# First cross attention projects its queries with tokens on partitions and turns them; the output of the differential attention is split into a high and a low part

## What was changed

In `l0x` (now in a function `cross_attention`, which `l1x` uses too) the queries are projected as the keys are: six matmuls of 512 columns from split x and split query weights. ACT copies them out of the bank and, after the sum of the keys' squares, squares them; PE turns them with four transposes, and ACT copies the turned queries ahead of the turned keys. One DVE reduction over eight heads sums the squares of this step's keys and of the last step's queries; one signal hands all eight sums to POOL, and one signal after POOL's two powers hands both back. The query weights are split in the first tile. In `l1a` the attended values and the output weights are split into high and low parts: twelve matmuls in place of four raw float32 ones, a DVE subtraction in each step, a split of the weights in the first tile. The layer norm's small operations in the cross attentions move to later steps.

```diff
         return {
-            "wq": Weights(two(a[:, 0:4096])),
...
-            "wo": Weights(heads(b[:, 8192:12288])),
+            "wo": Weights(heads(b[:, 8192:12288]), heads(ra(6144, 10240)), heads(rb(8192, 12288))),
...
+    def split_high(g):
+        c = slice(g * GW, (g + 1) * GW)
+        nc.scalar.activation(W["wq"].hi[:, :, c], W["wq"].raw[:, :, c], ACT.Copy)
+        nc.scalar.activation(W["wk"].hi[:, c], W["wk"].raw[:, c], ACT.Copy).then_inc(w_high.sem, 1)
...
+                def turn_qk():
+                    pe.wait_ge(*q_kept(s))
+                    if on(2):
+                        pe.wait_ge(*qT_ready(s - 1))
+                    for b in range(4):
+                        nc.tensor.transpose(PQT[:, b * P:(b + 1) * P], B.qr[:, b * P:(b + 1) * P], ident[:, :])
+                    pe.wait_ge(*k_ready(s))
+                    if g == 0:
+                        pe.wait_ge(*xT_ready(i + 1))
+                    if on(2):
+                        pe.wait_ge(*kT_ready(s - 1))
+                    for b in range(4):
+                        mm = nc.tensor.transpose(PKT[:, b * P:(b + 1) * P], B.kr[:, b * P:(b + 1) * P], ident[:, :])
+                    mm.then_inc(turned.sem, 1)
...
+                    if on(1):
+                        pe.wait_ge(*k_ready(s))
+                    product(nc, PK[:, :], [(B.cT, both(lambda w: w[:, g * GW:(g + 1) * GW], W["wk"]))]).then_inc(k_proj.sem, 1)
...
+                    product(nc, PQ[:, :], [(parts(lambda u: u[:, t * P:(t + 1) * P], B.xT),
+                                            both(lambda w: w[:, t, g * GW:(g + 1) * GW], W["wq"]))
+                                           for t in range(KT)]).then_inc(q_proj.sem, 1)
...
-                        for b in range(4):
-
-                            mm = nc.tensor.matmul(PV[:, b:b + 1], B.qsq[:, b * P:(b + 1) * P], chip.ones[:, 0:1],
-                                                  start=True, stop=True)
-                        mm.then_inc(q_ss.sem, 1)
...
+                    nc.scalar.activation(B.qT[:, h % 2, :], PQT[:, :], ACT.Copy).then_inc(qT_ready.sem, 1)
+                    nc.scalar.activation(B.kT[:, h % 2, :], PKT[:, :], ACT.Copy,
                                          scale=chip.gqk[:, 0:1]).then_inc(kT_ready.sem, 1)
...
-                        if qn:
-                            act.wait_ge(*k_proj(s + 1))
-                            if on(1):
-                                act.wait_ge(*k_ss(s))
-                            nc.scalar.activation(B.ksq[:, :], PK[:, :], ACT.Square).then_inc(k_sq.sem, 1)
-                        act.wait_ge(*q_proj(s + 1))
-                        nc.scalar.activation(B.qT[:, g % 2, :], PQ[:, :], ACT.Copy).then_inc(qT_ready.sem, 1)
-                        if qn:
-                            nc.scalar.activation(B.qsq[:, :], PQ[:, :], ACT.Square).then_inc(q_sq.sem, 1)
+                if on(0) and qn:
+                    act.wait_ge(*k_proj(s + 1))
+                    if on(1):
+                        act.wait_ge(*stat_sum(s))
+                    nc.scalar.activation(B.ksq[:, :], PK[:, :], ACT.Square).then_inc(k_sq.sem, 1)
+                    act.wait_ge(*q_proj(s + 1))
+                    nc.scalar.activation(B.qr[:, :], PQ[:, :], ACT.Copy).then_inc(q_kept.sem, 1)
+                    if on(1):
+                        act.wait_ge(*stat_sum(s + 1))
+                    nc.scalar.activation(B.qsq[:, :], PQ[:, :], ACT.Square).then_inc(q_sq.sem, 1)
...
+            def statistics(s, k_on, q_on):
+
+                if k_on:
+                    dve.wait_ge(*k_sq(s + 1))
+                if q_on:
+                    dve.wait_ge(*q_sq(s))
+                c = slice(0 if q_on else 4, 8 if k_on else 4)
+                squares = B.work[:, 2 * GW:4 * GW].rearrange("p (b k) -> p b k", b=8)
+                nc.vector.tensor_reduce(B.stat[:, c], squares[:, c, :], AX.X, ALU.add).then_inc(stat_sum.sem, 1)
+                dve.wait_ge(*stat_sum(s + 1))
+                nc.vector.tensor_scalar(B.stat_e[:, c], B.stat[:, c], 1.0 / P, LN_EPS, ALU.mult,
+                                        ALU.add).then_inc(stat_ready.sem, 1)
 
...
-                if on(1) and qn:
-                    dve.wait_ge(*q_ss(s))
-                    nc.vector.tensor_scalar(B.qe[:, 0:4], PV[:, 0:4], P * LN_EPS, None, ALU.add).then_inc(q_e.sem, 1)
...
+                if qn and (on(0) or on(1)):
+                    statistics(s, on(0), on(1))
+                if qn and on(0):
+                    dve.wait_ge(*stat_rs(s + 1))
+                    nc.vector.tensor_tensor(by_head(B.kr[:, :]), by_head(PK[:, :]),
+                                            B.stat_r[:, 4:8].unsqueeze(2).broadcast_to([P, 4, P]),
+                                            ALU.mult).then_inc(k_ready.sem, 1)
...
+                if qn and (on(0) or on(1)):
+                    pool.wait_ge(*stat_ready(s + 1))
+                    if on(0):
+                        if on(1):
+                            pool.wait_ge(*k_ready(s))
+                        last = nc.gpsimd.tensor_tensor(B.stat_r[:, 4:8], B.stat_e[:, 4:8], chip.mhalf[:, 0:4], ALU.pow)
+                    if on(1):
+                        last = nc.gpsimd.tensor_tensor(B.rqs[:, (g - 1) % 2, :], B.stat_e[:, 0:4], chip.mhalf[:, 0:4], ALU.pow)
+                    last.then_inc(stat_rs.sem, 1)
...
-        if not diff:
-            nc.scalar.activation(W["wo"].hi[:, 4 * g:4 * g + 4, :], W["wo"].raw[:, 4 * g:4 * g + 4, :], ACT.Copy)
+        nc.scalar.activation(W["wo"].hi[:, 4 * g:4 * g + 4, :], W["wo"].raw[:, 4 * g:4 * g + 4, :], ACT.Copy)
...
-        if not diff:
-            nc.vector.tensor_tensor(W["wo"].lo[:, 4 * g:4 * g + 4, :], W["wo"].raw[:, 4 * g:4 * g + 4, :],
-                                    W["wo"].hi[:, 4 * g:4 * g + 4, :].bitcast(F32), ALU.subtract)
+        nc.vector.tensor_tensor(W["wo"].lo[:, 4 * g:4 * g + 4, :], W["wo"].raw[:, 4 * g:4 * g + 4, :],
+                                W["wo"].hi[:, 4 * g:4 * g + 4, :].bitcast(F32), ALU.subtract)
...
-                    if diff:
-                        for b in range(4):
-                            mm = nc.tensor.matmul(PY[:, 0:D], B.oT32[:, h % 2, b * P:(b + 1) * P], W["wo"].raw[:, h * 4 + b, :],
-                                                  start=(h == 0 and b == 0), stop=(h == N - 1 and b == 3), skip_group_check=True)
-                    else:
-                        mm = product(nc, PY[:, 0:D], [(parts(lambda t: t[:, h % 2, b * P:(b + 1) * P], B.oT),
-                                                       both(lambda t: t[:, h * 4 + b, :], W["wo"])) for b in range(4)],
-                                     first=(h == 0), last=(h == N - 1), skip_group_check=True)
+                    mm = product(nc, PY[:, 0:D], [(parts(lambda t: t[:, h % 2, b * P:(b + 1) * P], B.oT),
+                                                   both(lambda t: t[:, h * 4 + b, :], W["wo"])) for b in range(4)],
+                                 first=(h == 0), last=(h == N - 1), skip_group_check=True)
...
-                if diff:
-                    nc.scalar.activation(B.oT32[:, (g - j) % 2, :], PO[:, :], ACT.Copy).then_inc(oT_ready.sem, 1)
-                else:
-                    nc.scalar.activation(B.oT[0][:, (g - j) % 2, :], PO[:, :], ACT.Copy).then_inc(oT_high.sem, 1)
+                nc.scalar.activation(B.oT[0][:, (g - j) % 2, :], PO[:, :], ACT.Copy).then_inc(oT_high.sem, 1)
...
+            def low_oT(s, g, j):
+                dve.wait_ge(*oT_high(s - j + 1))
+                c = (g - j) % 2
+                nc.vector.tensor_tensor(B.oT[1][:, c, :], PO[:, :], B.oT[0][:, c, :].bitcast(F32),
+                                        ALU.subtract).then_inc(oT_ready.sem, 1)
...
+                    if on(5):
+                        low_oT(s, g, 5)
...
```

More of the change, by code:

```diff
@@ L100, in weight_plan @@
         return {
-            "wq": Weights(two(a[:, 0:4096])),
+            "wq": Weights(two(a[:, 0:4096]), two(chip.over("X1", 0, 4096)), two(ra(0, 4096))),
             "wk": Weights(a[:, 4096:6144], ra(6144, 8192), ra(4096, 6144)),
@@ L239, in attention @@
     parts = lambda f, pair: (f(pair[0]), f(pair[1]))
[L240 to L245, removed]
+    PQ, PK, PQT, PKT, PS, PPT, PO, PY = chip.banks[:8]
     qn = L.qknorm
-    diff = L.name == "l1a"
-    masked = L.name == "l1x"
-    kslots = L.kcols // P
+    masked = not qn
     scale = L.scale
[L251 to L257, removed]
@@ L259, in attention @@
-    loaded = chip.loaded[L.name]
[L260 to L281, removed]
-            else:
-                last = nc.vector.tensor_tensor(low, raw, high.bitcast(F32), ALU.subtract)
-        return last
@@ L286, in attention @@
[L286 to L292, removed]
+    ident = chip.ident
+    loaded = chip.loaded[L.name]
+    n_loads = 16 * sum(w.raw is not None and k not in LATE.get(L.name, ()) for k, w in W.items())
+    G = T * N
+    by_head = lambda t: t.rearrange("p (b k) -> p b k", b=4)
```

(198 more changed lines are left out.)

565 lines of the change are left out of this document (94 added, 471 removed).

## What the kernel has to compute

```python
# l0x: 16 heads of 128; x [128, 256], ctx [128, 128] for each tile
q, k, v = x @ Wq, ctx @ Wk, ctx @ Wv             # each [128, 16, 128]
q = q * rsqrt(mean(q * q, -1) + 1e-5) * gq       # norm of each head
k = k * rsqrt(mean(k * k, -1) + 1e-5) * gk
y = softmax(q @ k.T * 128 ** -0.5) @ v @ Wo
# l1a: 16 heads of two halves of 64, rotary, windowed mask, 4 key/value heads
a = softmax(q1 @ k1.T + mask) - lam * softmax(q2 @ k2.T + mask)
a = relu(a); a = a / (sum(a) + 1e-6)
y = a @ v @ Wo
```

## The kernel as it stood

| | |
|---|---|
| measured time, median of 3 | 2787.84 us (2787.48 to 2791.93) |
| profiled execution: its own time, and its span | 2787.38 us, 2785.6 us |
| busy over the span | PE 84%, DVE 66%, ACT 59%, POOL 31% |
| `l0x`, 380 to 780 us: busy | PE 400.0 of 400 us, DVE 261.1, ACT 291.0, POOL 146.3; granted clock 1.00 |
| `l1a`, 1780 to 2190 us: busy | PE 410.0 of 410 us, DVE 324.1, ACT 341.9, POOL 198.2; granted clock 1.00 |
| one step of PE in `l0x`, start to start | 7.22 us (500.35 to 507.57): context product 0.78, scores 0.89, probabilities turned 0.35, output 1.52, sums of squares 0.81, keys turned 0.39, keys projected 0.78, queries projected 1.70 |
| one step of PE in `l1a`, start to start | 7.49 us (1900.04 to 1907.53) |
| DVE durations in us: 128, 256 and 512 elements per partition | 0.28, 0.41, 0.69 |

### Its profile

How to read it: one execution, slowest core, us unless ns; L and a number is a source line. 1 busy time by engine, 2 the same in 40 slices (tenths; PEclk the granted TensorE clock), 3 DMA queues, 4 the chain that set the end, 5 groups by cost and what they waited for, 6 DMA issues and landing times. The chain is left out here.

```text
span 2785.6 us, 56025 instructions
## 1 busy us (share of the span) xinstructions
PE 2327.6 (84%) x17626; PEld 2001.8 (72%) x17626; DVE 1847.3 (66%) x5088; ACT 1645.5 (59%) x5872; POOL 876.3 (31%) x1072
## 2 busy tenths in 40 slices
PE   2221499999979999999659994899999989999966
PEld 1010499999967888888439994688888879999844
DVE  3876466666667777777587774777777735555543
ACT  3221377777756666666417773788888845555521
POOL 0533333333322222222325553454455200000010
PEclk9555699999989999999859997999999999999988
DMA  5101300000000000000137774111111010000000
GB/s 217 38 21 56 111 5 4 6 4 6 4 1 1 0 0 0 0 0 0 70 119 260 251 246 133 18 18 18 17 17 17 2 39 6 6 6 6 2 0 30
DMA packets 64762, 122.04 MB, mean 44 GB/s; under 512 B 11085, under 2 KB 51312, under 8 KB 62520
## 3 DMA queue, kind: packets, MB, share of 16 engines
q0 software_dynamic: 23568, 63.85, 8.5%
q1 hardware_dynamic: 41128, 57.40, 5.9%
HBM read 99.65 MB, written 24.18 MB: 44 GB/s over the span
## 5 line engine op out<-in xcount | busy, mean ns | idle before, releaser
L1271 ACT ACTIVATE p<-bank,nm 128x128 f32<-128x128 f32 x896 | 317.6, 383 | 68.1 <-DVE nm L1437 68.1
L1589 POOL TENSOR_TENSOR work<-work 128x512 f32<-128x512 f32 x128 | 162.5, 1269 | 542.0 <-DVE work L1423 542.0
L476 PE MATMUL bank<-work,weights_a 128*128 128x128 f32 x2048 | 252.6, 277 | 1.2 <-ACT qko L610 0.7
L476 PEld LDWEIGHTS bank<-work,weights_a 128*128 128x128 f32 x2048 | 247.3, 194 | 7.6 <-ACT qko L610 0.9
L146 PE MATMUL bank<-weights_b_r,qko_r 128*128 128x256 f32 x1536 | 214.5, 289 | 0.0
L1437 DVE TENSOR_REDUCE nm<-bank 128x4 f32<-128x512 f32 x256 | 164.8, 685 | 62.5 <-PE bank L1118 62.5
L1271 ACT ACTIVATION_READ_ACCUMULATOR p<-bank,nm 128x1 f32 x896 | 198.9, 222 | 0.0
L146 PE MATMUL bank<-weights_b_r,xT_hi 128*128 128x256 f32 (+1 forms) x640 | 192.1, 337 | 0.9 <-ACT qko L1260 0.9
L146 PEld LDWEIGHTS bank<-weights_b_r,qko_r 128*128 128x128 f32 x1536 | 191.6, 190 | 0.5 <-DVE qko_r L740 0.4
L146 PE MATMUL bank<-weights_a_r,xT_hi 128*128 128x512 f32 (+1 forms) x384 | 154.6, 403 | 10.7 <-ACT qko L1260 4.6
L1118 PEld LDWEIGHTS bank<-qko 64*128 64x128 f32 x2048 | 124.3, 187 | 52.1 <-issue 50.8
(11 more groups left out here) (431 smaller groups left out, 6765.6 us busy)
## 6 DMA issues: line engine op xcount, KB each, us to landing
moe_out<-work SPq DMA_DIRECT2D x47, 256.0 KB, 2.9
weights_b<-l0a_wg_in SPq DMA_DIRECT2D x1, 2304.0 KB, 10.3
X<-x_in SPq DMA_DIRECT2D x1, 2048.0 KB, 17.5
weights_a<-l0x_wq_in SPq DMA_DIRECT2D x1, 2048.0 KB, 12.1
weights_a<-l0x_wo_in SPq DMA_DIRECT2D x2, 1024.0 KB, 19.0
work<-ctxT_in SPq DMA_DIRECT2D x32, 64.0 KB, 1.8
work<-ctx_in SPq DMA_DIRECT2D x32, 64.0 KB, 1.7
weights_b<-l0f_wq_in SPq DMA_DIRECT2D x1, 2048.0 KB, 8.7
```

Source lines behind the costliest of these rows:

```text
L476: mm = nc.tensor.matmul(PQ[:, b * P:(b + 1) * P], W["wq"].whole[:, t, c], B.xT32[:, t * P:(t + 1) * P], start=(t == 0), stop=(t == KT - 1))
L1271: e = nc.scalar.activation(p_buf(h, a)[:, b * P:(b + 1) * P], PSs[a][:, b * P:(b + 1) * P], ACT.Exp, bias=B.nm[:, j:j + 1], accum_out=B.su ...
L1589: nc.gpsimd.tensor_tensor(B.qr[:, :], B.t1[:, :], B.t2[:, :], ALU.add).then_inc(q_roped.sem, 1)
```

## Expected

The prediction took a ring through ACT, DVE and POOL, 9.2 us a step, to pace the first cross attention: 2788 + 126 + 5 - 8 + 4 = 2915 us; it predicted 2912, 8 times in 10 between 2865 and 2935.

## Timing with the edit

New time over old: 1.0441, so slower.

| | before | after |
|---|---|---|
| measured time, median | 2788.42 us (4 runs, 2787.48 to 2791.93) | 2911.41 us (4 runs, 2911.21 to 2912.48) |
| ratio, 95% interval | | 1.0441, 1.0428 to 1.0453 |
| span of the profiled execution | 2785.6 us | 2909.7 us |

What follows compares the result with a forecast made beforehand.

Steps and rivals of the forecast that it cites:

- The ring's growth: First cross attention: the closed chain through ACT, DVE and POOL grows from 7.10 to 9.2 us a step and sets the pace.
- the copy of the turned queries: First cross attention: this copy enters the chain ahead of that of the turned keys, adding 0.57 us a step.
- the reduction over eight heads: First cross attention: DVE's reduction takes eight heads, growing from 0.69 to about 1.23 us, 0.54 more a step.
- the second power: First cross attention: the keys' multiplication waits for both powers on POOL, one more of 1.00 us a step.
- PE's own gain: First cross attention: PE's work falls by 0.56 us, from 7.22 to 6.66 us a step.
- The way to the other side: First cross attention: ring looser than read, PE paces at 6.66 us, total 2745 us; chance of faster by over 0.2%: 0.07.
- 8 us less in the differential attention: PE's output falls from 1.73 to 1.52 us; 0.13 of the 0.21 us taken, times 64, gives -8 us.
- DVE's added 0.69 us: Differential attention: DVE gains 0.69 us a step on 324 of 410 us busy, which just fits.
- +4 for splitting the weights: Differential attention: splitting the output weights costs about 4 us.
- 126 for the steps: First cross attention: 2.0 us a step more than 7.22, times about 63 steps, +126 us.
- 5 for splitting the query weights: Query weights' split adds about 1.2 us to four groups, +5 us.

## Review

### Why the prediction was right, but for one term

**The cause.** The kernel became 123 us slower because a closed chain through ACT, DVE and POOL paces the first cross attention. It runs: exponentials, copies of the turned queries and keys, square of the new keys, reduction, powers, multiplication of the keys, and by DVE's order the low part and the maxima that the next exponentials need. It took 7.10 us before, just under PE's 7.22 us a step, and takes 9.09 after; all its steps together went from 455.2 to 574.0 us, 118.8 of 124 us of the profiled span. PE fell from 100% to 78% busy. The forecast was 2912 us, the time is 2911.41.

**The ring's growth, forecast 2.1 us.** This closed chain is the ring. It grew by 0.48 us for the copy of the turned queries (0.57 said), by 0.53 for the reduction over eight heads (0.54 said, where the forecast's own rate, 0.28 us for 256 elements, gives 0.56) and by 0.99 for the second power (1.00), 2.0 in all. That the second power is in series was shown from both sides. With the power of the keys signalled by itself, and no work removed, the kernel took 2855.0 us and a step 8.11. With one unused power put into the chain of the kernel before, it took 2841.3 us and a step 8.05 for 7.20, so the slack there was about 0.16 us, near the 0.12 that the rows gave. For the copies, putting the square ahead of both took the kernel to 2874.7 us. The reduction's part is read from the timeline alone; no run took it apart.

**PE's own gain, forecast 0.56 us a step and worth nothing.** PE does have the time to spare, and idles through it: in a step in which its rows show no wait it takes 6.74 us (507.80 to 514.54), near the 6.66 said. The way to the other side that was named, a ring looser than read with PE keeping the pace at 6.66 us, is excluded by the two runs on the powers. PE's granted clock was 0.98 in that stretch, against 1.00 before; it played no part that the runs show, since the step falls by 0.98 us when a power of 0.99 leaves the ring.

**The term that failed: 8 us less in the differential attention.** The output product did fall from 1.73 to 1.52 us of PE, as said, and DVE's added 0.69 us did fit. But the plain step stayed at 7.48 us (7.49 before). A second ring held it: attended values, their copy, eight exponentials, copy of the turned keys, PE's key and value product, scores. PE's gain became a wait of about a quarter of a microsecond for that copy. With the copy moved between the two halves of the exponentials the kernel after took 2900.9 us, 10.5 us less, with a plain step of 7.15 us; the same order in the kernel before took 2786.9 us against 2788.0, no difference. The forecast had -8 us for the steps and +4 for splitting the weights. From the first to the last attended values the stage took 464.5 us before and after, so the -8 was 0; from the first rotation to the first attended values, where the weights are split, it took 4.1 us more, as said. The whole stage grew by 3.4 us.

**Why the sum still hit.** The terms added up to 2915 us, and the forecast put 2912 without a reason. The differential attention came out 7 us above its terms (+3.4 for -4). The first cross attention came out 10 us below its own: 126 for the steps and 5 for splitting the query weights were said, 118.8 came in the steps and 1.8 ahead of them. The first was a wrong step, the second sizes; they cancelled for the most part, and that the time lies within 1 us of the forecast is luck.

**A limit of the simple ring.** With the square put ahead of both copies and the powers parted, 7.05 us were expected and 7.64 came (2825.3 us). DVE's division of the probabilities lies beside the square and is 0.32 us longer, which makes a plain step 7.38 us, and once a tile PE comes late with the projected keys. A ring has branches, and shortening one hands the pace to the next.

The Trainium skill, Perfetto Trace Analysis, section Optimizing Scalar/DVE Operations, says that grouping into larger operations can help "if the engine is saturated", and that where these engines are not saturated but cause gaps on others, breaking up instructions may let work end sooner. The trace agrees as far as it goes: DVE was 65% busy and POOL 37% before, neither saturated, and the joint reduction and the joint signal lengthened the chain that makes PE wait. Parting the signal alone, which breaks up no instruction, gave back 56 us; breaking up the reduction was not run. Its section Identifying the Most-Contended Engine advises to optimise the engine with the highest occupancy first, for PE by its weight loads. That was PE here (weight loads 385.8 of 400 us in the first cross attention), and relieving it gained nothing by itself, since one other chain was within 0.12 us of its pace and a second level with it.

### What to carry to other kernels

In a software pipeline with a fixed order on each engine, follow one instruction from step to step through every engine's order: if the chain closes, its length, without the waits in it, is a lower bound of the step, however idle the engines are. Before work is taken off a full engine, compare its step with the longest such ring, and look at what the change puts in series there, above all a signal that covers two results where the reader needs one. Where a gain on the full engine shows in no time, look for a wait behind one instruction's place in another engine's order: here moving one copy released it.

### What the runs showed of the hardware

- PE was 78% busy with regular waits, and the granted clock still averaged 0.98 in that stretch (500 to 800 us), against 1.00 at full load (500 to 700 us before). With the square moved ahead of the copies PE was 84% busy and the clock averaged 0.95 (500 to 860 us): regular waits cost their own length and a few per cent of clock.
- ACT copies of 128x512 have records of 0.60 us but follow each other by 0.48 (508.16 to 508.64): in a chain on one engine the distance of the starts counts, and only the last one its record.
- A power of 128x4 on POOL takes 1.01 us, more than DVE's pass over 128x512 (0.69 us), so two of them in a chain of 9.1 us are over a fifth of it.
